# Attention scores made twice: once for the row maxima, once with keys on the partitions

### What is the reference?

```python
xn = layernorm(x)                                   # (4, 512, 128)
q, k, v = proj(xn, Wq, bq), proj(xn, Wk, bk), proj(xn, Wv, bv)   # (4, 16, 512, 8)
rk, rv = embK[idx], embV[idx]                       # idx = clip(key - query, -64, 64) + 64
logits = einsum('bhqd,bhkd->bhqk', q, k) + einsum('bhqd,qkd->bhqk', q, rk)
w = softmax(logits)
out = einsum('bhqk,bhkd->bhqd', w, v) + einsum('bhqk,qkd->bhqd', w, rv)
s = merge_heads(out) @ Wo.T + bo
f = fp4_linear(silu(fp4_linear(xn, w_gate)) * fp4_linear(xn, w_up), w_down)
return x + s * silu(f)
```

### What was edited?

The scores are made twice. The first pass gives only the row minimum: VectorE adds the window and zeros in one pass over 512 columns, its result is not used further, and the key tiles are ordered so that the two tiles under the window come first. Every 8 heads the maxima are split into three bfloat16 parts, turned by TensorE, written to memory and read back as three more rows of the query stack; the key stack has three rows of ones there. The second pass, 16 steps later, has the keys as the stationary side, so the scores come out turned and shifted; the window is added by two float32 products with the identity. ScalarE makes the exponential straight from PSUM into the turned tiles. The turns, the in-place exponential and the separate minimum go. The value products come 22 steps after the scores in place of 10, the query ring has three places in place of two, the window ring six in place of four.

```diff
@@ VectorE
-                for i, (c, w, size) in enumerate(window_pieces(n // NH % QT)):
...
-                    dve.tensor_tensor_reduce(dst, src, rel, -1.0, BIG, ALU.add, ALU.min, mins[:, n % 8, i:i + 1])\
-                       .then_inc(v_acc, 1)
-            def row_minimum(n):
...
+                rel = bass.AP(flat.tensor, flat.offset + slot,
+                              [list(flat.ap[0]), [BRING * GRP * WIN - slot, 2], [1, WIN]])
+                row = p_s[n % 2][:, :].rearrange("p (a c) -> p a c", c=WIN)
+                dve.tensor_tensor_reduce(row, row, rel, -1.0, BIG, ALU.add, ALU.min,
+                                         mins[:, n // HB % 4, n % HB:n % HB + 1]).then_inc(v_l, 1)
+            def split_maxima(m):
...
+                dve.tensor_copy(max_parts[:, m % 2, 0, :], row).then_inc(v_max, 1)
...
+                dve.tensor_tensor(row, row, max_parts[:, m % 2, 0, :], ALU.subtract).then_inc(v_max, 1)
...
+                dve.tensor_copy(max_parts[:, m % 2, 1, :], row).then_inc(v_max, 1)
...
+                dve.tensor_tensor(max_parts[:, m % 2, 2, :], row, max_parts[:, m % 2, 1, :], ALU.subtract)\
+                   .then_inc(v_max, 1)
@@ ScalarE
             def probs(n):
-                act.wait_ge(v_l, n + 1)
-                act.activation(lrow[:, n % LRING, :], lrow[:, n % LRING, :], ACT.Exp, bias=mins[:, n % 8, 3:4],
-                               scale=-1.0).then_inc(a_p, 1)
-            def copy_probs(n):
-                act.wait_ge(t_t, n + 1)
+                act.wait_ge(t_st, n + 1)
...
-                act.activation(pT[:, n % PRING, :, :].rearrange("p a b -> p (a b)"), p_t[n % 2][:, :], ACT.Copy)\
-                   .then_inc(a_t, 1)
+                act.activation(pT[:, n % PRING, :, :].rearrange("p a b -> p (a b)"), p_t[n % 2][:, :], ACT.Exp)\
+                   .then_inc(a_p, 1)
@@ TensorE
+                source = key_columns(qt)
+                starts = [i for i in range(QT) if i == 0 or source[i] != source[i - 1] + P]
+                for i, end in zip(starts, starts[1:] + [QT]):
+                    last = pe.matmul(p_s[n % 2][:, i * P:end * P], stack(n),
+                                     k_st[0:SHIFT, b % 2, h // 2, source[i]:source[i] + (end - i) * P],
+                                     start=True, stop=True)
...
-                for t in range(QT):
-                    last = turn(p_t[n % 2][:, t * P:(t + 1) * P], lrow[:, n % LRING, t * P:(t + 1) * P])
+            def shifted_scores(n):
...
+                if n % HB == 0:
+                    pe.wait_ge(s_ml, 16 * (n // HB + 1))
                 if n >= 2:
-                    pe.wait_ge(a_t, n - 1)
+                    pe.wait_ge(a_p, n - 1)
+                source = key_columns(qt)
+                for i in (2, 3, 0, 1):
+                    t = TILE_AT[qt][i]
+                    dst = p_t[n % 2][:, t * P:(t + 1) * P]
+                    last = pe.matmul(dst, k_st[:, b % 2, h // 2, source[i]:source[i] + P], query_stack(n),
+                                     start=True, stop=(i >= 2))
+                    if i < 2:
+                        last = pe.matmul(dst, win[:, g % BRING, j, i * P:(i + 1) * P], ident[:, :],
+                                         start=False, stop=True)
```

More of the change, by code:

```diff
@@ L57 @@
 WIN = 2 * P
+HB = 8
+SHIFT = 2 * ROWS
 AHEAD = 3
-LRING = 6
+QRING = 3
 PRING = 2 * NH
-BRING = 4
-SRING = 2
+BRING = 6
+SRING = 3
 DRING = 2
 XT = 3 * P - 1
+TILE_AT = [(3, 0, 1, 2), (0, 1, 2, 3), (1, 2, 0, 3), (2, 3, 0, 1)]
 FCH = [(0, P), (P, P), (2 * P, F - 2 * P)]
@@ L71 @@
 BIG = 3.0e38
[L74 to L80, removed]
+LAG_ST, LAG_EXP, LAG_PV = 16, 17, 22
+UNIT_JOBS = {"xq": 7, "gate": 8, "up": 9, "ht": 22, "down": 33}
+BATCH_JOBS = {"xn": 3, "q": 5, "v": 27, "k": 29}
+LATE_JOBS = {"pvt": 42, "at": 50, "wo": 52}
+RELV_SLOTS = (34,) * 6 + (38,) * 6 + (42,) * 4
 RELV_STEPS = len(RELV_SLOTS)
@@ L83 @@
 W_SLOT = 0
-TAIL = 52
+TAIL = 60
 SLOTS = HEADS - NH + TAIL
+REL_AT = {g: g - 2 if g < AHEAD + 1 else GRP * (g - AHEAD) for g in range(2, GROUPS)}
+WINDOW_AT = {g: 5 if g == 2 else GRP * (g - 1) for g in range(2, GROUPS)}
+REL_IN = {n: g for g, n in REL_AT.items()}
+WINDOW_IN = {n: g for g, n in WINDOW_AT.items()}
 def due(n, offset):
@@ L107, in plan_jobs @@
         jobs += [(name, due_batch(n, at)) for name, at in BATCH_JOBS.items() if due_batch(n, at) is not None]
+        jobs += [(name, due(n, at)) for name, at in LATE_JOBS.items() if due(n, at) is not None]
     return {job: i for i, job in enumerate(jobs)}
@@ L141, in build @@
         rel_vr = sb("rel_vr", [P, P * DK])
+        rel_vl_first = sb("rel_vl_first", [P, P * DK])
+        rel_vr_last = sb("rel_vr_last", [P, P * DK])
         vec_rows = sb("vec_rows", [4, P])
@@ L157, in build @@
         steps = sb("steps", [P, GRP, P])
-        win = sb("win", [P, BRING, GRP, WIN])
-        lrow = sb("lrow", [P, LRING, S])
-        mins = sb("mins", [P, 8, 4])
+        win_zero = sb("win", [P, BRING * GRP * WIN + WIN])
+        win = win_zero[:, 0:BRING * GRP * WIN].rearrange("p (b g c) -> p b g c", b=BRING, g=GRP)
+        mins = sb("mins", [P, 4, HB])
+        max_parts = sb("max_parts", [P, 2, 3, HB], BF16)
+        maxT = sb("maxT", [3 * HB, 2, P], BF16)
         pT = sb("pT", [P, PRING, QT, P])
@@ L236, in build @@
         s_pk = [sem(f"k_parts_written{i}") for i in range(2)]
-        s_ql = [sem(f"q_stack_loaded{i}") for i in range(2)]
+        s_ql = [sem(f"q_stack_loaded{i}") for i in range(QRING)]
         s_kl = [sem(f"k_stack_loaded{i}") for i in range(2)]
@@ L240, in build @@
         s_br = [sem(f"window_loaded{i}") for i in range(BRING)]
+        s_one = sem("key_ones_loaded")
+        s_mw = sem("maxima_written")
+        s_ml = sem("maxima_loaded")
         s_xe = sem("x_end_loaded")
@@ L259, in build @@
         v_rt = sem("relative_value_tables_ready")
+        g_etab = sem("edge_tables_zeroed")
+        a_edge = sem("edge_tables_ready")
         a_xnT = sem("xnT_ready")
@@ L271, in build @@
         t_s = sem("scores_done")
-        v_acc = sem("partial_minima_done")
+        v_zero = sem("window_zeros_ready")
+        g_edge = sem("window_edges_zeroed")
         v_l = sem("score_rows_done")
+        g_one = sem("ones_ready")
+        v_max = sem("maxima_split_steps")
+        t_max = sem("maxima_transposed")
+        a_max = sem("maxima_copied")
+        t_st = sem("shifted_scores_transposed_done")
         a_p = sem("probs_done")
-        t_t = sem("probs_transposed")
-        a_t = sem("probs_copied")
         t_pv = sem("pv_group_done")
@@ L305, in job_free, with window_edge, edges_before, query_stack @@
                 eng.wait_ge(m_free, JOB[(name, i)])
[L307 to L322, removed]
+        def window_edge(g):
+            qt = g * GRP // NH % QT
+            return {0: (0, 64), QT - 1: (192, WIN)}.get(qt)
+        def edges_before(g):
+            return sum(window_edge(i) is not None for i in range(g))
         def rel_needs(eng, n_group):
             hb = n_group * GRP // (2 * NH)
-            eng.wait_ge(s_ql[hb % 2], 16 * 6 * (hb // 2 + 1))
+            eng.wait_ge(s_ql[hb % QRING], 16 * 6 * (hb // QRING + 1))
+        def query_stack(n):
+            u, h = divmod(n, NH)
+            return q_st[:, u // 2 % QRING, h, u % 2 * P:(u % 2 + 1) * P]
+        def key_columns(qt):
+            return [t * P + (S if t < qt else 0) for t in TILE_AT[qt]]
         block = ctx.enter_context(nc.Block())
@@ L360, in write_q_parts @@
                 if b >= 2:
-                    sp.wait_ge(s_ql[0], 16 * 6 * (b - 1))
-                    sp.wait_ge(s_ql[1], 16 * 6 * (b - 1))
+                    for hb in (2 * b - 4, 2 * b - 3):
+                        sp.wait_ge(s_ql[hb % QRING], 16 * 6 * (hb // QRING + 1))
                 for a in range(3):
@@ L389, in load_q @@
                     sp.wait_ge(s_pq[b % 2], 16 * 3 * (b // 2 + 1))
[L390 to L392 removed]
+                    sp.wait_ge(g_qz, min(hb + 1, QRING))
+                    if hb >= QRING:
+                        sp.wait_ge(t_st, 2 * NH * (hb - QRING + 1))
                 e, (g, gn) = i // 3, Q_RUNS[i % 3]
@@ L412, in load_window, with write_maxima, load_maxima @@
                 if g >= BRING:
-                    sp.wait_ge(v_l, GRP * (g - BRING + 1))
-                sp.dma_start(win[:, g % BRING, :, :], d_skew[g % SRING].rearrange("g p c -> p g c"))\
+                    sp.wait_ge(t_st, GRP * (g - BRING + 1))
+                lo, hi = {None: (0, WIN), (0, 64): (64, WIN), (192, WIN): (0, 192)}[window_edge(g)]
+                sp.dma_start(win[:, g % BRING, :, lo:hi], d_skew[g % SRING].rearrange("g p c -> p g c")[:, :, lo:hi])\
                   .then_inc(s_br[g % BRING], 16)
+            def write_maxima(m):
+                sp.wait_ge(a_max, m + 1)
+                if m >= 2:
+                    sp.wait_ge(s_ml, 16 * (m - 1))
+                sp.dma_start(d_max[m % 2].rearrange("a h q -> (a h) q"), maxT[:, m % 2, :]).then_inc(s_mw, 16)
```

(174 more changed lines are left out.)

67 lines of the change are left out of this document (25 added, 42 removed).

### Where does the old version spend its time?

One profiled execution on the slowest core, in us unless ns is written; L12 is line 12 of the kernel. 1 busy time (PEld: TensorE's weight loads), 2 busy tenths in 40 slices (PEclk: granted clock), 3 DMA queues, 4 the chain that ended last, 5 costly groups with the idle time before them and its releaser, 6 DMA issues.

```text
span 506.6 us, 17411 instructions
## 1 busy us (share of the span) xinstructions
PE 431.3 (85%) x6239; PEld 305.2 (60%) x6239; DVE 418.0 (83%) x2022; ACT 381.5 (75%) x763; POOL 328.2 (65%) x398
## 2 busy tenths in 40 slices
PE   3313886999889898999899898999799999999994
PEld 1101544777667566777667575677567677776762
DVE  5798489799689789898689789898699998898852
ACT  2203686988688896988778887989698888898860
POOL 5363536658476856868575866877675858585564
PEclk9999899999899999999989999999999999999997
DMA  6586654357564553276845453376745453434300
GB/s 175 139 152 155 162 156 130 120 160 193 121 167 111 161 163 121 86 213 175 182 135 143 126 152 108 102 214 155 181 133 152 144 150 113 147 117 133 110 14 17
DMA packets 93204, 70.78 MB, mean 140 GB/s; under 512 B 4988, under 2 KB 92862, under 8 KB 93118
## 3 DMA queue, kind: packets, MB, share of 16 engines
q1 hardware_dynamic: 93118, 69.66, 51.0%
HBM read 46.45 MB, written 23.21 MB: 138 GB/s over the span
## 4 chain that ended last, share of the span: by engine, by line
PE 53%; POOL 12%; DVE 10%; DMA 9%; ACT 7%; issue 7%; SPq 1%; POOLq 0%; ACTq 0%; DVEq 0%
PE p_t L1098 15%; PE p_pv L1198 8%; PE p_rv L1224 7%; DVE lrow L914 5%; PE p_s L1172 4%; PE p_m L1098 4%; PE p_m L1262 4%; PE p_s L1171 3%; DMA d_skew<-d_rows 3%; POOL d_rows L563 3%; DMA win<-d_skew 3%; ACT lrow L695 3%; POOL steps L560 2%; PE p_r L1159 2%; DMA k_st<-d_parts 2%
## 5 line engine op out<-in xcount | busy, mean ns | idle before, releaser
L695 ACT ACTIVATE lrow<-lrow,mins 128x512 f32<-128x512 f32 x256 | 186.9, 730 | 11.6 <-DVE mins L919 11.1
L1098 PE MATMUL p_t<-ident,lrow 128*128 128x128 f32 x1024 | 158.7, 278 | 13.4 <-ACT pT L703 11.2
L703 ACT ACTIVATE pT<-p_t 128x512 f32<-128x512 f32 x256 | 153.9, 602 | 2.3 <-PE p_t L1098 2.0
L1098 PEld LDWEIGHTS p_t<-ident,lrow 128*128 128x128 f32 x1024 | 118.1, 142 | 42.9 <-issue 21.0
L914 DVE CUSTOM_DVE_ANT_0 lrow<-p_s,zeros 128x256 f32<-128x256 f32 (+2 forms) x256 | 93.7, 384 | 52.6 <-PE p_s L1172 35.7
L914 DVE CUSTOM_DVE_ANT_0 lrow<-p_s,win 128x128 f32<-128x128 f32 (+2 forms) x320 | 103.4, 338 | 0.0
L563 POOL TENSOR_TENSOR d_rows<-d_rows,steps 128x512 f32<-128x512 f32 x64 | 81.9, 1280 | 5.0
L1172 PE MATMUL p_s<-k_st,q_st 96*128 96x512 bf16 (+3 forms) x256 | 78.7, 307 | 6.4 <-DMA k_st<-d_parts 5.3
L1198 PE MATMUL p_pv<-pT,vv 128*9 128x128 f32 x2048 | 80.8, 276 | 0.0
L560 POOL TENSOR_TENSOR steps<-band,d_rows 128x512 f32<-128x512 f32 x64 | 68.1, 1064 | 12.8 <-ACT d_rows L711 12.7
L1171 PE MATMUL p_s<-k_st,q_st 96*128 96x128 bf16 (+2 forms) x192 | 53.5, 279 | 6.4 <-DVE mins L914 6.3
(11 more groups left out here) (144 smaller groups left out, 690.9 us busy)
## 6 DMA issues: line engine op xcount, KB each, us to landing
win<-d_skew SPq DMA_DIRECT2D x64, 512.0 KB, 4.1
d_skew<-d_rows SPq DMA_DIRECT2D x64, 256.0 KB, 3.8
d_parts<-qk_parts SPq DMA_DIRECT2D x12, 224.0 KB, 3.2
k_st<-d_parts SPq DMA_DIRECT2D x8, 336.0 KB
k_st<-d_parts SPq DMA_DIRECT2D x8, 224.0 KB
d_parts<-qk_parts SPq DMA_DIRECT2D x12, 128.0 KB, 3.2
q_st<-d_parts SPq DMA_DIRECT2D x16, 96.0 KB
d_skew<-zeros SPq DMA_DIRECT2D x2, 512.0 KB, 4.6
```

The source lines that it names most:

```text
L695: act.activation(lrow[:, n % LRING, :], lrow[:, n % LRING, :], ACT.Exp, bias=mins[:, n % 8, 3:4], scale=-1.0).then_inc(a_p, 1)
L703: act.activation(pT[:, n % PRING, :, :].rearrange("p a b -> p (a b)"), p_t[n % 2][:, :], ACT.Copy)\
L1098: return pe.transpose(dst, src, ident[0:rows, 0:rows])
```

### How long did it take before?

| what | value |
|---|---|
| median time (lowest to highest of 3) | 506.85 us (504.51 to 510.31) |
| the profiled execution, its own time | 508.31 us |
| its span in the trace | 506.6 us |
| TensorE matmul busy | 431.3 us, 85% |
| VectorE busy | 418.0 us, 83% |
| ScalarE busy | 381.5 us, 75% |
| GpSimd busy | 328.2 us, 65% |
| chain that ended last | PE 53%, POOL 12%, DVE 10%, DMA 9%, ACT 7%, issue 7% |
| turning the tiles, 1024 matmuls (L1098, p_t) | 158.7 us busy, 278 ns each, 13.4 us idle before |
| copying them out (L703) | 153.9 us busy, 602 ns each |

### What was predicted before the run?

The prediction took TensorE to bound the steady state. It summed 507 + 76 (added TensorE work) - 30 (idle time won back) - 15 (hidden in pipelining) to about 538 us, with 8 in 10 between 508 and 570.

### Faster or slower?

Slower: a run takes 23.7% more time than it did.

The changed kernel took 628.09 us (median of 4 runs, 626.84 to 629.02) against 507.88 us for the kernel before: a ratio of 1.237, with a 95% interval from 1.229 to 1.245. It is slower by about 120 us.

The account below looks back on a forecast made before the run.

Parts of the forecast that it names:

- The term that failed: TensorE's idle time, 7 us of 100, some 30 us over the steady work: a 16-step lag wins most back.
- another 15 us as hidden in pipelining: On TensorE, some of the 71 us of added second-pass work hides in pipelining, entered as minus 15 us.
- VectorE and ScalarE do not set the pace: In the steady state, removing ScalarE's in-place exponential (186.9 us) and merging VectorE's pieces only takes away waits.
- The term for TensorE's work: On TensorE, 0.71 us replaces 0.43 us a head, 71 us over 256 heads; with 5 us more, 76 us.
- 5 us besides: On TensorE, extra pieces of the first scores and 32 turns of maxima add perhaps 5 us.
- the window's two float32 products: In TensorE's second pass, two instructions each, sized like the down projection's products: about 0.45 us a head.
- The strongest case on the other side: Second scores nearer 0.5 us a head and TensorE's idle gaps closed: about 495 us; faster by over 1%, chance 0.2.

### Why was the prediction wrong?

The direction was forecast rightly, slower; the time was not: 538 us with a range to 570 us, measured 628 us.

**The main cause of the measured time is a wait, not TensorE's work.** The change moves the end of the attention to later steps. With that GpSimd's folding of the relative values comes one step behind its inputs from VectorE, in place of five, and one step ahead of the gate product of the feed-forward, in place of seven. GpSimd waits 61.4 us in all at the head of that folding for VectorE (0.0 before); VectorE, which needs the gate product for its next maximum, waits 49.5 us for GpSimd (1.8 before); and TensorE waits 37.7 us for VectorE's minima to free a score buffer. With the folding put one step later, and nothing else changed, the kernel took 562.6 us: 65.5 of the 120 us are gone. No figure of the prediction covers this, although the change as described moves the value products from 10 to 22 steps behind the scores.

**The term that failed is the idle time.** The prediction counted 30 us of TensorE's idle time as won back by the longer lag, and another 15 us as hidden in pipelining. The idle time grew from 75 to 123 us instead. The step behind it was the sentence that VectorE and ScalarE do not set the pace, so that changing their work only takes away waits. VectorE's busy time in fact grew, from 418.0 to 438.4 us, but it is the order of the work that made the waits: with the folding one step later VectorE was as busy (439.4 us) and the kernel 65.5 us faster. The lag of 16 steps did not uncouple the stages here, because GpSimd, which works for both the attention and the feed-forward, stopped at the head of its queue.

**The split of the maxima was not priced at all.** By size it is nothing, 8 columns four times per eight heads. It took VectorE 0.25 + 0.89 + 0.26 + 0.94 = 2.3 us a time, since most of its subtractions ended only with a GpSimd operation that was running (0.94 to 1.79 us, against 0.17 us where none ran). With the maxima in one part, the changed kernel took 607.0 us, 21 us less; with the folding moved as well, it gave 12.3 us more than that move alone, to 550.2 us.

**The term for TensorE's work came out near by luck.** It was 76 us: 0.71 us for a head's second pass in place of 0.43 us, and 5 us besides. The second pass takes 0.78 us, so 0.35 us more a head, and 256 heads would make 90 us. The mis-sized part is the window's two float32 products, 0.55 us measured for the 0.45 us that were read off the down projection. TensorE's busy time did grow by 72 us, but part of that is a lower clock, 0.921 in place of 0.984: with the folding moved and the maxima in one part it is 472.8 us at a clock of 0.962, 41.5 us over before. That this is less than 90 us goes with smaller busy times of other groups (the relative products went from 36.7 to 26.9 us, the first scores from 132.2 to 103.7 us); what made them smaller was not tried. Nor does the term act as the prediction had it. With the two window products left out, the changed kernel took 618.5 us, only 9.6 us less; with the folding moved and the maxima in one part, leaving them out gave 527.1 us, 23 us less than with them. TensorE was busy 93 of 100 us in the kernel before, and the prediction took it for the limit; in the changed kernel the waits came ahead of it.

**The strongest case on the other side**, 495 us if the idle gaps close and the second pass streams at 0.5 us, did not come near. The second pass takes 0.78 us. With the folding moved and the maxima in one part the gaps closed to 2 us of 100 in the fullest stage, and the kernel still took 550 us; without the products as well it took 527 us.

**What the prediction left out at the end of the run:** after the last first score there were 23.2 us before and there are 38.2 us now, because 16 second passes with their values remain. Moving the folding and keeping the maxima in one part left this as it was (37.3 us).

**What stays open.** With the folding moved and the maxima in one part 43 us of the trace's span remain over the kernel before, 14 of them in the end and 27 in the steady steps. By busy time it is TensorE's longer stream: its idle time is 76.9 us, against 75.3 us before, and its busy time is 41.5 us longer. But leaving out the window products takes 99 us off that busy time and only 23 us off the kernel, with 49.2 us of waits for VectorE's minima in their place. So how the 27 us divide between TensorE's stream and the work of VectorE and GpSimd was not settled. Nor was it shown whether the moved folding helps by its place behind the gate product or by its distance from its inputs, as one step changes both.

### What carries over to other kernels?

When a diff renumbers steps of a software pipeline, write down, for every engine whose jobs moved, what now stands ahead of what in its queue and what the first of them waits for. A job that is small can still stop the kernel, if a job that others need stands behind it. A quick test is to move the suspect by one step: here one number was worth 65 us, while taking out 1024 matmuls was worth 10.

### What did the runs show of the hardware?

**Small VectorE operations waited for GpSimd.** A subtraction of 128x8 elements, with both inputs in SBUF (the on-chip memory that both engines read), took 0.17 us alone. Where it began during a GpSimd operation, 52 times of 64 in the changed kernel, it took 0.94 to 1.79 us and ended with that operation, within 0.04 us. The single pass over the scores, which reads PSUM and the window, stayed at 0.69 us in the changed kernel, whatever GpSimd did (668 to 734 ns). The Trainium skill, page "SBUF — State Buffer", section "Who interferes with whom", says that one pair of SBUF ports is shared by VectorE and GpSimd as an exclusive lock, and that a VectorE instruction with two SBUF inputs contends with a GpSimd instruction that reads SBUF; these rows agree.

**A short stop of TensorE cost twice.** These are the stages around one wait of TensorE for VectorE's minima in the changed kernel (window in us; busy us of TensorE's matmuls, its weight loads, VectorE, ScalarE and GpSimd; granted clock; DMA share, GB/s):

```profile
215.00:219.00 4.00, 0.55 (x5) 0.35 (x4) 0.74 (x2) 1.05 (x2) 3.15 (x4) 1.00 0.51 136
219.00:223.00 4.00, 3.50 (x18) 2.92 (x18) 3.86 (x11) 0.30 (x2) 3.04 (x3) 0.60 0.67 181
223.00:227.00 4.00, 3.99 (x102) 3.49 (x102) 2.83 (x11) 1.57 (x6) 0.42 (x2) 0.98 0.25 71
```

TensorE was busy 0.55 of 4 us, while its granted clock still read 1.00; in the next 4 us its granted clock was 0.60, so mostly the lower of its two levels (1.2 and 2.4 GHz), and the product with the window took 0.53 us from start to start (220.00 to 220.53) in place of 0.28 us; then the clock was back at 0.98. That is part of why a wait of 38 us was worth 65 us when it went: with the folding behind the gate product TensorE's idle time fell by 38 us and its busy time, for the same instructions at a clock of 0.964 in place of 0.921, by 29 us. The Trainium skill, page "TensorE: Matmul & The Clock Gate", section "HAM oscillation — how this bites in real kernels", tells of the same in a kernel whose matmuls wait for DMA between bursts: each burst starts at the lower clock.
